# Top-k attention on one core: the selections' transposes and comparison moved to a DMA and to ScalarE

## Chip, core and metric

The kernel runs on one core of a Trainium2 chip. The metric is the device time of one launch in microseconds (us), the median of the runs shown; lower is better.

## What is computed

`x` is 4 x 2048 x 256. After a layer norm, `xn` goes through an attention and a small feed-forward part, and both are added to `x`.

```python
xn = _layernorm(x)
q, k, v = proj(wq, bq), proj(wk, bk), proj(wv, bv)          # 16 heads of 16
k_work, v_work = k[:, :, A:], v[:, :, A:]                    # A = 2048 - 128 = 1920
idx_scores = relu(einsum('bse,bae->bsa', xn @ wqi.T + bqi, xn[:, :A] @ wki.T + bki))
_, top_idx = top_k(idx_scores, 64)                           # of 1920, for each query
scores_assoc = q . k[top_idx] / 4
scores_work  = q . k_work / 4, with the last token's future masked
weights = softmax(concat([scores_assoc, scores_work]))
out = (weights . [v[top_idx], v_work]) @ wo.T + bo
result = x + out + ffn(xn)
```

So each query attends to 64 of the first 1920 keys, picked by an index score of its own, and to the last 128 keys.

## The kernel before

The 8192 tokens are cut into 16 chunks of 512, a chunk into 4 tiles of 128 queries. Four chunks share one batch and its keys.

**Phase one** computes norms, projections, feed-forward and index projections chunk by chunk (16 blocks), and stores them in DRAM. Beside blocks 2 to 15 it already does, in small slots (`EARLY_SLOTS`), the selections of the first four tiles.

**Phase two** is the attention. A chunk is 64 *steps*: 4 groups of 4 heads (quads), and in each 16 key tiles of 128. In step s TensorE (PE) computes the transposed scores of 4 heads into PSUM (L1321, 16 matmuls; two *turns* of two heads each; a ring of three PSUM buffers, so a turn waits until ScalarE has read the turn three before it). For the first 15 key tiles it then adds -1e30 where a query did not select a key: matmuls of `exclude_diag` with `masks` (L1233, `exclude`). ScalarE (ACT) takes the exponential of each turn (L1104), and PE multiplies the exponentials of step s-1 with the values (L1276, `weigh_values`). A quarter of a chunk, 16 steps, is called a tile's stretch here, because in it the selection of one tile of the *next* chunk is worked out:

- VectorE (DVE) finds the 64 largest index scores by 8 pairs of MAX8 and MATCH_REPLACE8 over 128 x 1920 (`topk_op`, L358, L360), which overwrite what was picked with -1. Index scores are 0 or more otherwise. One such operation is issued a step.
- DVE then writes `left_out` = (score >= 0) as bf16 (L364): 1 where a key is left out.
- PE turns `left_out`, 128 queries x 1920 keys, into 15 blocks of 128 x 128 in the PSUM bank `misc` (`fill_mask`, L331), 8 blocks in the step with r = 10 and 7 in that with r = 13 (r is the step's number in the stretch of 16).
- ACT copies them into `masks` of the next chunk (`drain_mask`, L347).

`misc` is one bank, shared by jobs that take turns: norm, turn, proj (output of the chunk before), window (maxima over the last 128 keys, drained by DVE, L288), mask and shift. `misc_jobs` gives each job its step, and a job's fill waits until the job before it is drained. At r = 11 and r = 15 the *pairs* (L1222, drained by ACT, L1086) compute index scores two tiles ahead, through the ring of score buffers.

SyncE (SP) issues in one queue, in order: residual rows, 6 chained loads of the next chunk's queries (each waits for the one before it), the index queries of a tile (L233, twice 32 KB), the output rows, and 12 loads of the shift rows (L269). GpSimd (POOL) loads the next batch's keys and values while the last chunk of a batch and the first of the next are worked on: for each quad 6 loads of keys (L254) and 13 of values (L262), each of which waits for the one before it. The first quad's chain starts when step 15 of the batch's last chunk has used the old keys; PE's `wait_quad` before a quad's first step waits for its chain.

Of the kernel before, what the change touches and what calls it, by code (L numbers as in the profile page):

```python
# [10 lines left out]
P = 128  # L11

TOKENS = BATCH * SEQ
# [64 lines left out]
PAIR_STEPS = (11, 15)  # L78


def misc_jobs():
# [21 lines left out]
MASK_SPLIT = (0, 8, ASSOC_TILES)  # L103
PRO_JOBS = INDEX_LEAD * INDEX_PIECES + MASK_LEAD * 2 + TILES * QUADS + 1


def needed(n, kind, arg):

    if kind in ("norm", "turn", "proj"):
        return n > 0  # L110
    if kind == "mask":
        return TILES * n + arg[0] + MASK_LEAD < TOKENS // P
    return n + 1 < CHUNKS
# [39 lines left out]
def early_slots():  # L153
# [6 lines left out]
    for g in range(MASK_LEAD):  # L160
        first = FIRST_OP + OPS * (g + 1) + 5
        for i in range(2):
            at[first + i] = ("mask", g, i)
        for i in range(INDEX_PIECES):
            at[first + 2 + i] = ("index", g + 2, i)
# [26 lines left out]
class Shared:  # L192


    def __init__(self, nc, ctx, index_qk, values, ident, ident_b):
# [33 lines left out]
        self.topk_step, self.topk_done = sem("topk_step"), sem("topk_done")  # L229

# [94 lines left out]
    def fill_mask(self, pe, count, tile, i):  # L325

        pe.wait_ge(self.misc_drained, count)
        pe.wait_ge(self.topk_done, tile + 1)
        lo, hi = MASK_SPLIT[i], MASK_SPLIT[i + 1]
        for a in range(lo, hi):  # L330
            tr = self.nc.tensor.transpose(self.misc[:, :].bitcast(mybir.dt.bfloat16)[:, (a - lo) * P:(a - lo + 1) * P],  # L331
                                     self.left_out[:, a * P:(a + 1) * P], self.ident_b[:, :])
        tr.then_inc(self.misc_filled, 1)

# [8 lines left out]
    def drain_mask(self, act, count, masks_u, t, i):  # L343

        act.wait_ge(self.misc_filled, count + 1)
        lo, hi = MASK_SPLIT[i], MASK_SPLIT[i + 1]
        self.nc.scalar.copy(masks_u[:, lo:hi, t * P:(t + 1) * P],  # L347
                       self.misc[:, :].bitcast(mybir.dt.bfloat16)[:, 0:(hi - lo) * P].rearrange("p (a s) -> p a s", s=P)).then_inc(self.misc_drained, 1)

    def topk_op(self, dve, tile, p, r, scored_by=None):  # L350

        if r < 2 * (TOPK // 8):
            if r == 0:
                dve.wait_ge(*scored_by)
            else:
                dve.wait_ge(self.topk_step, 2 * (TOPK // 8) * tile + r)
            if r % 2 == 0:
                self.nc.vector.max(self.top8[:, :], self.index_scores[p][:, :]).then_inc(self.topk_step, 1)  # L358
            else:
                self.nc.vector.match_replace(self.index_scores[p][:, :], self.top8[:, :], self.index_scores[p][:, :], -1.0)\  # L360
                    .then_inc(self.topk_step, 1)
# [34 lines left out]
def phase_one(nc, select, x_rows, wq, bq, wk, bk, wv, bv, wo, bo, wqi, bqi, wki, bki, Win, bin_, W1, b1, W2, b2,  # L396
# [18 lines left out]
    with ExitStack() as ctx:  # L415
# [70 lines left out]

        def slot(k, point):
# [18 lines left out]
        def _(sp):  # L506
# [12 lines left out]
            def block_of(k, m, u):  # L519
# [24 lines left out]

                sp.wait_ge(res_ready, k + 1)
# [68 lines left out]
        def _(act):  # L614
# [22 lines left out]
            def beside(k, point):  # L637

                if slot(k, point) in EARLY_SLOTS:
# [3 lines left out]
                    elif kind == "mask":  # L643
                        select.drain_mask(act, pro_job(kind, g, i), select.first_masks, g, i)
# [48 lines left out]
        def _(dve):  # L693
# [72 lines left out]
            def beside(k, point):  # L766

                if 0 <= slot(k, point) - FIRST_OP < TOPK_LEAD * OPS + TOPK_AHEAD:
                    g, r = divmod(slot(k, point) - FIRST_OP, OPS)
                    if r == OPS - 1 and g > 0:  # L770
                        dve.wait_ge(select.misc_filled, pro_job("mask", g - 1, 1) + 1)
# [615 lines left out]
```

## Time and profile before

| | us |
|---|---|
| median of 3 runs | 3175.24 (3168.39 to 3177.43) |
| the profiled execution | 3185.81 |
| its span | 3183.6 |
| PE busy | 3046.9 (96%) |
| VectorE busy | 2698.1 (85%) |
| ScalarE busy | 2447.4 (77%) |
| GpSimd busy | 326.9 (10%) |

The span is what the trace covers; the profiled execution is 2.2 us longer than its span. A busy time is the sum of an engine's own instructions, so engines overlap. Phase two begins at about 470 us and a chunk of it takes 168.5 us.

### The profile page before, as it was taken

To read this page: it belongs to the slowest core of one execution; us is meant where nothing else is said; L and a number is where in the kernel's file an instruction comes from. 1 tells how busy PE (TensorE), PEld (TensorE's weight loads), DVE (VectorE), ACT (ScalarE), POOL (GpSimd) and SP (SyncE) were. 2 spreads that over 40 slices of the span, in tenths; PEclk is the share of its full clock that TensorE was granted. 3 is DMA by queue.
4 is the path that set the end of the run, shared out by engine and by line. 5 is a ranking of instruction groups with operands and counts; after the bars stand their busy time and mean duration, and the time that the engine had idled before them with its cause. 6 is when DMAs were issued, how large, how long until landed. Compare 5 with 4: busy or idle time off the path is not lost.

```text
span 3183.6 us, 97048 instructions
## 1 busy us (share of the span) xinstructions
PE 3046.9 (96%) x44346; PEld 1171.3 (37%) x44346; DVE 2698.1 (85%) x2541; ACT 2447.4 (77%) x2735; POOL 326.9 (10%) x453
## 2 busy tenths in 40 slices
PE   6888988999999999999999999999999999999998
PEld 3444442333333333333333333333333333333333
DVE  4498967999899999999999999999999898999600
ACT  3554557878788888888887878788888888888886
POOL 3332342000000111000000111000001110000000
PEclk9999999999999999999999999999999999999998
DMA  3665454010101241101012131101012311010000
GB/s 115 150 154 138 130 142 65 11 30 4 37 15 38 43 67 40 33 11 27 21 25 45 41 68 27 30 10 32 15 41 44 63 40 33 10 27 13 9 15 8
DMA packets 160000, 148.58 MB, mean 47 GB/s; under 512 B 54388, under 2 KB 149399, under 8 KB 159575
## 3 DMA queue, kind: packets, MB, share of 16 engines
q1 hardware_dynamic: 143318, 108.51, 14.3%
q0 software_dynamic: 14368, 33.38, 5.5%
q8 instruction: 359, 5.88, 0.8%
q14 instruction: 67, 0.54, 0.1%
q10 hardware_dynamic: 1888, 0.28, 0.1%
HBM read 86.26 MB, written 55.05 MB: 44 GB/s over the span
## 4 chain that ended last, share of the span: by engine, by line
PE 51%; DVE 24%; ACT 8%; issue 2%; DVEq 0%; ACTq 0%
PE outs L1276 18%; PE scores L1321 16%; DVE top L358 10%; DVE index_scores L360 8%; PE scores L1233 7%; ACT probs L1104 6%; DVE maxima L288 4%; PE scores L1222 4%; PE misc L1257 2%; ACT masks L347 2%; PE misc L1243 1%; PE misc L331 1%; DVE left_out L364 1%; PE misc L276 1%; PE misc L1249 1%
## 5 line engine op out<-in xcount | busy, mean ns | idle before, releaser
L1104 ACT ACTIVATE probs<-scores 128x1024 f32<-128x1024 f32 x2048 | 1980.1, 1022 | 475.1 <-PE scores L1233 447.8
L358 DVE MAX8 top<-index_scores 128x8 f32<-128x1920 f32 x512 | 1103.8, 2156 | 9.0 <-issue 0.7
L360 DVE MATCH_REPLACE8 index_scores<-top,index_scores 128x1920 f32<-128x1920 f32 x512 | 1096.8, 2142 | 0.0
L1321 PE MATMUL scores<-queries,keys 99*32 99x512 bf16 x16384 | 1081.8, 380 | 14.8 <-issue 14.6
L1276 PE MATMUL outs<-probs,v_sb 128*17 128x512 f32 x8192 | 1079.1, 600 | 9.4 <-ACT heads_out L1077 6.9
L1321 PEld LDWEIGHTS scores<-queries,keys 99*32 99x32 bf16 x16384 | 470.7, 96 | 866.2 <-issue 627.5
L1233 PE MATMUL scores<-masks,exclude_diag 32*32 32x512 bf16 x15360 | 419.5, 386 | 3.3 <-issue 3.3
L1233 PEld LDWEIGHTS scores<-masks,exclude_diag 32*32 32x32 bf16 x15360 | 132.3, 88 | 413.7 <-issue 413.7
L1276 PEld LDWEIGHTS outs<-probs,v_sb 128*17 128x17 f32 x8192 | 137.2, 95 | 262.2 <-issue 121.1
L288 DVE TENSOR_REDUCE maxima<-misc 128x4 f32<-128x512 f32 x256 | 173.7, 678 | 58.5 <-PE misc L276 58.2
L1123 DVE RECIPROCAL inverse<-misc 128x16 f32<-128x16 f32 x64 | 15.9, 249 | 170.1 <-PE misc L1243 170.1
L1222 PE MATMUL scores<-index_k,index_q 64*128 64x480 f32 x464 | 124.8, 615 | 8.3 <-ACT probs L1104 8.3
L262 POOL DMA_DIRECT2D v_sb<-values x182 | 97.2, 536 | 340.8 <-DMA v_sb<-values 286.3
L347 ACT COPY masks<-misc 128x1024 bf16<-128x1024 bf16 (+1 forms) x128 | 123.7, 966 | 1.4 <-PE misc L331 1.3
L891 PE MATMUL bank<-xnT,wT 128*128 128x512 f32 x256 | 118.3, 605 | 0.0
L1086 ACT ACTIVATE index_scores<-scores 128x960 f32<-128x960 f32 x116 | 114.6, 988 | 0.0
L276 PE MATMUL misc<-window_keys,queries 96*128 96x128 bf16 x1024 | 101.9, 222 | 8.5 <-issue 5.8
L238 POOL DMA_DIRECT2D index_k<-index_qk x8 | 4.2, 527 | 1013.3 <-PE scores L1222 1005.0
L254 POOL DMA_DIRECT2D keys<-k_parts x84 | 46.1, 550 | 557.0 <-PE outs L1276 280.5
L331 PE MATMUL misc<-ident_b,left_out 128*128 128x128 bf16 x960 | 76.2, 221 | 27.4 <-DVE maxima L288 18.0
L671 ACT ACTIVATE keys<-sT,b_c,w_c 128x512 f32<-128x512 f32 x128 | 97.4, 820 | 0.0
L276 PEld LDWEIGHTS misc<-window_keys,queries 96*128 96x128 bf16 x1024 | 58.8, 98 | 70.0 <-issue 65.3
(107 smaller groups left out, 1561.8 us busy)
## 6 DMA issues: line engine op xcount, KB each, us to landing
queries<-q_parts SPq DMA_DIRECT2D x96, 256.0 KB, 4.2
keys<-k_parts POOLq DMA_DIRECT2D x84, 256.0 KB, 4.7
q_parts<-parts SPq DMA_DIRECT2D x32, 384.0 KB, 3.3
k_parts<-parts SPq DMA_DIRECT2D x32, 384.0 KB, 2.8
keys<-in_L_attn_x_dram SPq DMA_DIRECT2D x18, 512.0 KB, 4.1
values<-v_out SPq DMA_DIRECT2D x16, 544.0 KB, 5.3
residual<-res SPq DMA_DIRECT2D x16, 512.0 KB, 3.1
y<-residual SPq DMA_DIRECT2D x16, 512.0 KB, 3.8
```

The source lines that it names most:

```text
L276: mm = self.nc.tensor.matmul(self.misc[:, j * WINDOW:(j + 1) * WINDOW], queries[0:STACK, 4 * q + j, t * P:(t + 1) * P], self.window_keys[0 ...
L288: self.nc.vector.reduce_max(self.maxima[:, t, 4 * q:4 * q + 4], self.misc[:, :].rearrange("p (h w) -> p h w", h=4), mybir.AxisListType.X). ...
L347: self.nc.scalar.copy(masks_u[:, lo:hi, t * P:(t + 1) * P], self.misc[:, :].bitcast(mybir.dt.bfloat16)[:, 0:(hi - lo) * P].rearrange("p (a ...
L358: self.nc.vector.max(self.top8[:, :], self.index_scores[p][:, :]).then_inc(self.topk_step, 1)
L360: self.nc.vector.match_replace(self.index_scores[p][:, :], self.top8[:, :], self.index_scores[p][:, :], -1.0)\
L891: mm = nc.tensor.matmul(out_bank(f"{name}{o}")[:, :], wT[:, i, c, o * P:(o + 1) * P], xnT[:, c], start=c == 0, stop=c == CC - 1)
L1086: nc.scalar.activation(select.index_scores[p][:, :].rearrange("p (a c) -> p a c", a=2)[:, :, i * PIECE:(i + 1) * PIECE], scores[:, buf * 2 ...
L1104: nc.scalar.activation(probs[s % 2][:, 2 * h:2 * h + 2], scores[:, buf * 2 * CHUNK:(buf + 1) * 2 * CHUNK] .rearrange("p (a s) -> p a s", a ...
L1222: mm = nc.tensor.matmul(score_bank(turn, half)[:, 0:PIECE], select.index_q[p][rows, :], select.index_k[rows, i * PIECE:(i + 1) * PIECE], s ...
L1233: mm = nc.tensor.matmul(score_bank(turns_before(n, s) + j // 2, j % 2)[to, :], exclude_diag[at, at], masks[u][at, tile, :], start=False, s ...
L1276: mm = nc.tensor.matmul(outs[32 * j:32 * j + V_COLS, :], v_sb[:, q, j, kt * V_COLS:(kt + 1) * V_COLS], probs[s % 2][:, j], start=kt == 0, ...
L1321: mm = nc.tensor.matmul(score_bank(turn, j)[c * BLOCK:(c + 1) * BLOCK, :], keys[0:ROWS, head, at:at + BLOCK], queries[u][0:ROWS, head, :], ...
```

## The change

The comparison leaves VectorE. ScalarE writes `left_out` as Relu(x + 1) of the index scores, with its own instruction at r = 9 of a stretch (`keep_rest`). What was picked is -1 and becomes 0; what was not is 1 or more. The 15 transposes of a tile on PE and the two copies on ScalarE go away; SP issues one transposing DMA from `left_out` straight into `masks` (`turn_mask`). The mask jobs leave the `misc` schedule, and the window jobs are spread over the steps that are free now. SP loads the shift rows ahead of the last tile's transposing DMA. ScalarE overwrites `left_out` only after the tile before has been turned, and PE waits at a chunk's start for all its tiles.

```diff
-    for t in range(TILES):
-        for i, r in enumerate((10, 13)):
-            at[WINDOW_STEPS * t + r] = ("mask", (t, i))
...
-    def fill_mask(self, pe, count, tile, i):
...
-    def drain_mask(self, act, count, masks_u, t, i):
...
+    def turn_mask(self, sp, tile, masks_u):
+
+        sp.wait_ge(self.topk_done, tile + 1)
+        at = tile % TILES * P
+        sp.dma_start(masks_u[:, :, at:at + P], self.left_out[:, :], transpose=True).then_inc(self.masks_turned, 16)
...
-            dve.wait_ge(self.topk_step, 2 * (TOPK // 8) * (tile + 1))
-            self.nc.vector.tensor_scalar(self.left_out[:, :], self.index_scores[p][:, :], 0.0, None, mybir.AluOpType.is_ge)\
-                .then_inc(self.topk_done, 1)
+    def keep_rest(self, act, tile):
+
+        act.wait_ge(self.topk_step, 2 * (TOPK // 8) * (tile + 1))
+        if tile > 0:
+            act.wait_ge(self.masks_turned, 16 * tile)
+        self.nc.scalar.activation(self.left_out[:, :], self.index_scores[tile % 2][:, :], mybir.ActivationFunctionType.Relu,
+                                  bias=1.0).then_inc(self.topk_done, 1)
...
+        TURNS = (8, 10, 12, 14)
+
+        KEEP_SLOTS = [FIRST_OP + OPS * (g + 1) + 6 for g in range(MASK_LEAD)]
...
+                if k in TURNS:
+                    select.turn_mask(sp, TURNS.index(k), select.first_masks)
...
+                        tile = TILES * n + t + MASK_LEAD
+                        if t == TILES - 1 and n + 1 < CHUNKS:
+                            sp.wait_ge(shift_split, n + 2)
+                            select.load_shift(sp, queries[1 - u], shift_loaded[1 - u])
+                        if tile < TOKENS // P:
+                            if t == 0:
+                                sp.wait_ge(scored, turns_before(n, 0))
+                            select.turn_mask(sp, tile, masks[1 - u])
...
-                        if s in JOBS[n]:
-                            pos, kind, arg = JOBS[n][s]
-                            if kind == "mask":
-                                select.drain_mask(act, jobs_before(n) + pos, masks[1 - u], *arg)
+                        t, r = divmod(s, WINDOW_STEPS)
+                        tile = TILES * n + t + MASK_LEAD
+                        if r == KEEP_STEP and tile < TOKENS // P:
+                            select.keep_rest(act, tile)
...
+                    pe.wait_ge(select.masks_turned, 16 * TILES * (n + 1))
```

ScalarE's instructions around the selection of one tile in phase two, first before, from the exponentials of r = 9 to those of r = 14 (`probs<-scores` is the exponential of one turn, `index_scores<-scores` drains a pair):

```order
L1104 ACTIVATE probs<-scores 128x1024 [waits probs_used,scored]
L1104 ACTIVATE probs<-scores 128x1024 [waits scored]
L1104 ACTIVATE probs<-scores 128x1024 [waits probs_used,scored]
L1104 ACTIVATE probs<-scores 128x1024 [waits scored]
L347 COPY masks<-misc 128x8x128 [waits misc_filled]
L1104 ACTIVATE probs<-scores 128x1024 [waits probs_used,scored]
L1104 ACTIVATE probs<-scores 128x1024 [waits scored]
L1086 ACTIVATE index_scores<-scores 128x2x480 [waits topk_done,scored]
L1104 ACTIVATE probs<-scores 128x1024 [waits probs_used,scored]
L1104 ACTIVATE probs<-scores 128x1024 [waits scored]
L1104 ACTIVATE probs<-scores 128x1024 [waits probs_used,scored]
L1104 ACTIVATE probs<-scores 128x1024 [waits scored]
```

and in the changed kernel, from r = 9 to r = 12:

```order
L1098 ACTIVATE probs<-scores 128x1024 [waits probs_used,scored]
L1098 ACTIVATE probs<-scores 128x1024 [waits scored]
L350 ACTIVATE left_out<-index_scores 128x1920 [waits masks_turned,topk_step]
L1098 ACTIVATE probs<-scores 128x1024 [waits probs_used,scored]
L1098 ACTIVATE probs<-scores 128x1024 [waits scored]
L1098 ACTIVATE probs<-scores 128x1024 [waits probs_used,scored]
L1098 ACTIVATE probs<-scores 128x1024 [waits scored]
L1080 ACTIVATE index_scores<-scores 128x2x480 [waits topk_done,scored]
L1098 ACTIVATE probs<-scores 128x1024 [waits probs_used,scored]
L1098 ACTIVATE probs<-scores 128x1024 [waits scored]
```

Two copies, behind the exponentials of r = 10 and r = 13, have become one instruction over 1920 columns behind those of r = 9, and nothing stands between the exponentials of r = 10 and r = 11.

SP's queue in a chunk of phase two, before, from the first index queries to the shift rows:

```order
L233 DMA index_q<-index_qk 64x128 [waits scored]
L233 DMA index_q<-index_qk 64x128
L1036 DMA out_dram<-y 128x4x256 [waits misc_drained]
L233 DMA index_q<-index_qk 64x128 [waits scored]
L233 DMA index_q<-index_qk 64x128
```

and in the changed kernel, from the same place to the chunk's end:

```order
L227 DMA index_q<-index_qk 64x128 [waits scored]
L227 DMA index_q<-index_qk 64x128
L331 DMA_TRANSPOSE masks<-left_out 128x15x128 [waits topk_done,scored]
L1033 DMA out_dram<-y 128x4x256 [waits misc_drained]
L227 DMA index_q<-index_qk 64x128 [waits scored]
L227 DMA index_q<-index_qk 64x128
L331 DMA_TRANSPOSE masks<-left_out 128x15x128 [waits topk_done]
L227 DMA index_q<-index_qk 64x128 [waits scored]
L227 DMA index_q<-index_qk 64x128
L331 DMA_TRANSPOSE masks<-left_out 128x15x128 [waits topk_done]
L227 DMA index_q<-index_qk 64x128 [waits scored]
L227 DMA index_q<-index_qk 64x128
```

A DMA_TRANSPOSE, which waits for ScalarE's instruction (`topk_done`), now stands behind each tile's index queries; the fourth of a chunk stands behind the 12 shift rows, last before the next chunk.

## Rows read from the trace of the kernel before

**Rows 1.** Windows, one chunk of phase two (window, its us, busy us, clock, DMA share, GB/s)
```profile
1325.00:1493.50 168.50, 166.20 (x2710) 61.14 (x2694) 157.91 (x132) 139.21 (x148) 0.00 (x0) 1.00 0.09 20
```
**Rows 2.** Timeline of PE, jobs and plain steps (start, us, line)
```profile
1178.85 0.66 PE L1249 MATMUL misc<-ident,normed 128*128 128x128 f32 x4
...
1265.28 0.40 PE L276 MATMUL misc<-window_keys,queries 96*128 96x128 bf16 x4
...
1308.03 0.62 PE L331 MATMUL misc<-ident_b,left_out 128*128 128x128 bf16 x8
1308.58 1.05 PE L1276 MATMUL outs<-probs,v_sb 128*17 128x512 f32 x8
...
1314.88 1.05 PE L1321 MATMUL scores<-queries,keys 99*32 99x512 bf16 x16
1315.86 0.43 PE L1233 MATMUL scores<-masks,exclude_diag 32*32 32x512 bf16 x16
1316.23 0.56 PE L331 MATMUL misc<-ident_b,left_out 128*128 128x128 bf16 x7
```
**Rows 3.** Timeline of ACT, exponentials of r = 9, 10 and 12
```profile
1305.93 1.94 ACT L1104 ACTIVATE probs<-scores 128x1024 f32<-128x1024 f32 x2 [0.28 <-PE scores L1233]
1308.14 1.94 ACT L1104 ACTIVATE probs<-scores 128x1024 f32<-128x1024 f32 x2 [0.28 <-PE scores L1233]
...
1314.13 1.94 ACT L1104 ACTIVATE probs<-scores 128x1024 f32<-128x1024 f32 x2 [0.42 <-PE scores L1233]
```
**Rows 4.** Waits, who waited for whom (us in total, times, longest)
```profile
PE misc L331 <- DVE maxima L288: 18.0, 30, 0.6
```
**Rows 5.** Groups by line (out<-in, count, busy us, mean ns, idle before)
```profile
L671 ACT ACTIVATE keys<-sT,b_c,w_c 128x512 f32<-128x512 f32 x128 | 97.4, 820 | 0.0
L1077 ACT ACTIVATE heads_out<-outs 128x512 f32<-128x512 f32 x64 | 38.6, 603 | 7.1 <-PE outs L1276 7.1
L1104 ACT ACTIVATE probs<-scores 128x1024 f32<-128x1024 f32 x2048 | 1980.1, 1022 | 475.1 <-PE scores L1233 447.8 <-PE scores L1321 23.7
L364 DVE TENSOR_SCALAR left_out<-index_scores 128x1920 bf16<-128x1920 f32 x64 | 74.2, 1160 | 6.5
```
**Rows 6.** Waits of DVE in phase one, 190 to 430 us, the longest
```profile
DVE keys L784 <- ACT squares L665: 12.3, 7, 2.8
```
**Rows 7.** Timeline of PE, first scores of a new batch's last quad, three boundaries
```profile
1283.71 1.05 PE L1321 MATMUL scores<-queries,keys 99*32 99x512 bf16 x16
...
1958.60 1.05 PE L1321 MATMUL scores<-queries,keys 99*32 99x512 bf16 x16
...
2634.86 1.90 PE L1321 MATMUL scores<-queries,keys 99*32 99x512 bf16 x16 [2.35 <-issue]
```
**Rows 8.** Timeline of POOL, that quad's last load, the same boundaries
```profile
1279.31 0.57 POOL L262 DMA_DIRECT2D v_sb<-values  x1 [1.54 <-DMA v_sb<-values]
...
1955.26 0.57 POOL L262 DMA_DIRECT2D v_sb<-values  x1 [1.58 <-DMA v_sb<-values]
...
2632.72 0.57 POOL L262 DMA_DIRECT2D v_sb<-values  x1 [1.68 <-DMA v_sb<-values]
```
**Rows 9.** Windows, six key loads of a quad: alone, and twice beside SP's query loads
```profile
1093.96:1123.66 29.70, 28.51 (x479) 10.04 (x471) 28.26 (x20) 25.20 (x28) 3.06 (x8) 1.00 0.31 57
1155.38:1189.55 34.17, 34.17 (x552) 13.56 (x544) 30.46 (x30) 27.35 (x29) 3.62 (x8) 1.00 0.73 96
2509.39:2541.85 32.46, 32.46 (x523) 12.76 (x519) 30.59 (x29) 24.43 (x27) 3.88 (x6) 1.00 0.59 93
```
**Rows 10.** DMA: SP's queue (packets, MB, share), two issues (KB, us to landing)
```profile
q1 hardware_dynamic: 143318, 108.51, 14.3%
queries<-shift_parts SPq DMA_DIRECT2D x192, 4.0 KB, 1.8
q_parts<-parts SPq DMA_DIRECT2D x32, 384.0 KB, 3.3
```
**Rows 11.** Timeline of PE, the next chunk's first scores
```profile
1323.78 1.05 PE L1321 MATMUL scores<-queries,keys 99*32 99x512 bf16 x16
```

More of the change, by code:

```diff
@@ L78 @@
 PAIR_STEPS = (11, 15)
+KEEP_STEP = 9
 def misc_jobs():
@@ L161, in early_slots @@
         first = FIRST_OP + OPS * (g + 1) + 5
-        for i in range(2):
-            at[first + i] = ("mask", g, i)
         for i in range(INDEX_PIECES):
@@ L229, in __init__ @@
         self.topk_step, self.topk_done = sem("topk_step"), sem("topk_done")
+        self.masks_turned = sem("masks_turned")
     def load_index_q(self, sp, tile, p):
@@ L323, in fill_index @@
                          start=True, stop=True).then_inc(self.misc_filled, 1)
-    def fill_mask(self, pe, count, tile, i):
[L327 to L333, printed above, removed]
     def drain_index(self, act, count, tile, p, i):
@@ new lines, in turn_mask @@
+    def turn_mask(self, sp, tile, masks_u):
+        sp.wait_ge(self.topk_done, tile + 1)
+        at = tile % TILES * P
+        sp.dma_start(masks_u[:, :, at:at + P], self.left_out[:, :], transpose=True).then_inc(self.masks_turned, 16)
+    def topk_op(self, dve, tile, p, r, scored_by=None):
+        if r == 0:
+            dve.wait_ge(*scored_by)
+        if tile > 0 or r > 0:
+            dve.wait_ge(self.topk_step, 2 * (TOPK // 8) * tile + r)
+        if r % 2 == 0:
+            self.nc.vector.max(self.top8[:, :], self.index_scores[p][:, :]).then_inc(self.topk_step, 1)
+        else:
+            self.nc.vector.match_replace(self.index_scores[p][:, :], self.top8[:, :], self.index_scores[p][:, :], -1.0)\
+                .then_inc(self.topk_step, 1)
@@ L637, in beside @@
             def beside(k, point):
+                if slot(k, point) in KEEP_SLOTS:
+                    select.keep_rest(act, KEEP_SLOTS.index(slot(k, point)))
                 if slot(k, point) in EARLY_SLOTS:
@@ L769, in beside @@
                     g, r = divmod(slot(k, point) - FIRST_OP, OPS)
-                    if r == OPS - 1 and g > 0:
-                        dve.wait_ge(select.misc_filled, pro_job("mask", g - 1, 1) + 1)
-                    select.topk_op(dve, g, g % 2, r, (select.misc_drained, pro_job("index", g, 3) + 1))
+                    if r < OPS - 1:
+                        select.topk_op(dve, g, g % 2, r, (select.misc_drained, pro_job("index", g, 3) + 1))
             def block_of(k, m, u):
@@ L860, in beside @@
                         select.fill_index(pe, pro_job(kind, g, i), g, g % 2, i, 1)
-                    elif kind == "mask":
-                        select.fill_mask(pe, pro_job(kind, g, i), g, i)
                     elif kind == "window":
@@ L1189, in _ @@
                         select.topk_op(dve, tile, p, r, scored_by)
-                        if r == WINDOW_STEPS - 1:
-                            if t > 0:
-                                dve.wait_ge(misc_filled, jobs_before(n) + job_position(n, "mask", (t - 1, 1)) + 1)
-                            elif n > 0:
-                                dve.wait_ge(misc_filled, jobs_before(n - 1) + job_position(n - 1, "mask", (TILES - 1, 1)) + 1)
-                            else:
-                                dve.wait_ge(misc_filled, pro_job("mask", MASK_LEAD - 1, 1) + 1)
-                            select.topk_op(dve, tile, p, r + 1)
             last = jobs_before(CHUNKS)
@@ L1330, in _ @@
                             count = jobs_before(n) + pos
-                            if kind == "mask":
-                                select.fill_mask(pe, count, TILES * n + arg[0] + MASK_LEAD, arg[1])
-                            elif kind == "window":
+                            if kind == "window":
                                 if arg == (0, 0):
```

24 lines of the change are left out of this document (1 added, 23 removed).

## The prediction

> **What bounds the kernel now.** I first read the window over a whole chunk of phase two, since 2700 of the 3184 us are 16 such chunks. PE is busy 166.2 of 168.5 us and VectorE 157.9; ScalarE's 139.2 look comfortable, and the DMA share is 0.09 [rows 1]. PE's busy time counts overlapping ends, so I went on to the timelines. In a plain step ScalarE's two exponentials take 1.94 us and then it waits 0.28 us for PE: a step lasts 2.21 us (1305.93 to 1308.14), and PE has no gap in it [rows 2, 3]. So PE sets the pace, with ScalarE only 0.28 us behind it in every plain step. Third, the waits: PE's mask job waits for VectorE's maxima 30 times, 18.0 us in all [rows 4]. Last, the three batch boundaries. There GpSimd's chain of loads for the new batch's last quad ends just before PE needs it. Its last load is issued at 1279.31, 1955.26 and 2632.72; at the third boundary PE stands still 2.35 us and goes on at 2634.86, so such a load needs 2.14 us from issue to use [rows 7, 8]. The slack is therefore 1283.71 - 1281.45 = 2.3 us at the first boundary, 1958.60 - 1957.40 = 1.2 us at the second and none at the third.
>
> **What leaves PE.** A tile's 8 transposes hold the step up by 1308.58 - 1308.03 = 0.55 us. That is their row's 0.62 us less 0.07 us under the next instruction, so the 7 others (0.56) cost 0.49 us: 1.04 us a tile [rows 2]. Phase two has 60 such tiles (15 chunks of 4): 62.4 us. With the mask job go its 18.0 us of waiting [rows 4]; the window jobs move by a step or so and I leave their waits as they are. Together 80.4 us.
>
> **What ScalarE's new instruction costs PE.** The trace has no ScalarE instruction over 1920 columns. From 603 ns at 512 columns and 1022 at 1024 each column costs 0.818 ns, so 1920 take 603 + 1408 x 0.818 = 1755 ns. The row with an SBUF source and per-partition operands takes 820 ns at 512, 217 more, which gives 1.97 us [rows 5]. Bounds 1.75 and 1.97; I take 1.90, nearer to the SBUF row since this instruction reads SBUF too. Two instructions in a row overlap by 2 x 1.02 - 1.94 = 0.10 us, so it fills 1.80 us. The exponentials of r = 10 then start 1.80 - 0.28 = 1.52 us late. PE can go on meanwhile only as far as the ring lets it: the second half of the next scores needs the buffer of the first exponential. In a plain step it starts at 1314.88 + 0.49 = 1315.37, while that exponential ends at 1314.13 + 0.97 = 1315.10: 0.27 us of margin [rows 2, 3]. PE thus loses 1.52 - 0.27 = 1.25 us. Where a window job (0.40 - 0.07 = 0.33 us) stands at r = 10, in the second and third tile, it loses 0.92; in the first, where a turn job of 0.59 us stands at r = 9, it loses 0.66 [rows 2]. A chunk: 1.25 + 2 x 0.92 + 0.66 = 3.75 us, 15 chunks 56 us. The pair at r = 11 then waits some 0.15 us more, since it needs the second exponential of r = 10, 0.96 us after the first, and PE's work until there is 0.49 + 0.36 us: 60 x 0.15 = 9 us. The copies that go away give nothing back: they stood behind job steps that PE had lengthened itself. So the steady gain is 80 - 56 - 9 = **15 us**, 1.0 us a chunk. The sign of this term hangs on a stall of 1.1 us a tile against a saving of 1.3.
>
> On VectorE, 1.16 us a tile go [rows 5]. In phase two it is not the last to be waited for, which makes that worth nothing beyond the 18 us. In phase one it hardly waits between 190 and 430 us, the longest entry being 12.3 us in seven waits [rows 6]; there the four comparisons, 1.07 us each without overlap, should give **4 us**.
>
> There is a page that speaks against moving the comparison. The Trainium skill, ScalarE: Activation LUTs, Rules for kernel authors, puts relu and additions on VectorE. The trace agrees as far as it can: VectorE's form took 1.16 us against an expected 1.90. By busy time the move loses; by the chain it only counts where it falls.
>
> **What the DMA costs.** The trace has no transposing DMA, so I bound one of 128 x 1920 in bf16, 480 KB. Below: 384 KB of stores land in 3.3 us [rows 10]. Above: SP's queue takes 0.143 x 16 x 3183.6 / 143318 = 50.8 ns a packet. Cut into pieces of 256 bytes, 480 KB are 1920 pieces and 6.1 us over 16 engines; of 128 bytes 12.2, of 64 bytes 24.4; the landing of a tiny transfer adds 1.8 us [rows 10]. I take 8 us, between the two nearest of these. It must be done before PE's wait at the chunk's start. For a chunk's last tile the time is: exponentials of r = 9 done at 1305.93 + 1.94 = 1307.87, ScalarE's instruction to 1309.67; next chunk's scores at 1323.78, less 1.04 of transposes, plus 1.40 of new stall [rows 3, 11]. That leaves **14.5 us**, so 8 are hidden. The other three tiles have a chunk. SP's own queue has room: the shift rows are issued before r = 9 of the last tile, and the next queue entries belong to the next chunk.
>
> It also meets GpSimd's chains at the boundaries. Six key loads take 29.70 us alone and 34.17 and 32.46 beside SP's six query loads of 256 KB [rows 9]: 3.6 us for 1536 KB on average, so 1.13 us for 480 KB. Between the start of the first quad's chain and the first use of the last quad lie 1.5 chunks, with six transposes: 6.8 us. Bounds 0 and, at the 128-byte pieces, 3.4 us each (the delay was 4.47 us for 0.73 x 34.17 - 0.31 x 29.70 = 15.7 us of engine time, a ratio of 0.28). The chain doesn't shrink with PE's gain of 1.5 us in that stretch either. So the boundaries stall by 6.8 + 1.5 less the slack: 6.0, 7.1 and 8.3 us, together **21 us**.
>
> Sum: -15 - 4 + 21 = +2 us on the profiled execution's 3185.8. That execution stands 10.6 us above the median shown, 3175.24; the difference carries over, so I forecast 3177 us, no measurable change (about 0.3%, 9.5 us, is what a measurement of this kernel can tell).
>
> **Rivals.** *Faster:* transposes hardly touch GpSimd's chain (the steady DMA share is 0.09 [rows 1], and the chain is mostly latency), and ScalarE's instruction takes 1.75 us. The steady gain is then 15 + 9 = 24 us, the boundaries stall 0.1, 1.2 and 2.4 us: -24 - 4 + 4 = -24, 3151 us. Against it: rows 9 show that traffic of SP does slow that chain.
>
> *Slower, a late transpose:* the mechanism is PE's wait for `masks_turned` at each chunk's start. It decides from a DMA of 14.5 us on. At 20 us it costs 5.5 x 15 = 82 us: 3259. For it: pieces between 128 and 64 bytes give 14 to 26 us. Against it: 384 KB of stores land in 3.3 us [rows 10]. The Trainium skill, VectorE: DVE Perf Modes, The three transpose paths, lists 1309 ns for one 128 x 128 block by DMA; taken 15 times that is an estimate of 19.6 us, on this rival's side. Another page, Advanced Engine Details and Errata, X-Bar Transpose (TRN2), has transposing DMAs as fast as regular ones, which would be the low end.
>
> *Slower, the chain:* the DMA is under 14.5 us but keeps the 16 engines busy for 12: 3.4 us for each of 18 meetings instead of 1.13, 41 us more, 3218.
>
> **How the numbers follow.** My own case gets 0.45 (no change 0.27, slower 0.12, faster 0.06, since both the stall per tile and the boundary are uncertain by 10 us), the faster rival 0.28 (0.24 faster, 0.04 no change), the late transpose 0.17, the chain 0.10. Faster 0.30, no change 0.31, slower 0.39. The range goes from 3148, just under the faster rival, to 3262, just over the late transpose at 20 us; outside stay pieces of 64 bytes, and a ScalarE instruction behind which PE does not stall.
>
> **What would show each step.** Transposes gone and PE's L331 waits with them; ScalarE's instruction between 1.75 and 1.97 us, and behind it a PE wait for the exponentials of about 1.1 us, 60 times; a plain chunk of 167.5 us against 168.5; a landing of the DMA near 8 us and no wait for it at chunk starts; waits of 6 to 8 us at the last quads of the three boundaries. I am wrong if chunk starts show a wait, if PE does not stall behind r = 9, or if the boundaries stay as they are.

## The result and the profile after

| | before | changed |
|---|---|---|
| median of 20 runs, us | 3175.53 | 3156.62 |
| range, us | 3168.39 to 3183.54 | 3145.07 to 3167.77 |
| profiled execution, its span, us | 3185.81, 3183.6 | 3157.25, 3155.4 |

The ratio is 0.9938, 95% interval 0.9927 to 0.9948: the change makes the kernel **0.6% faster, by 19 us**. The forecast was no measurable change, 3177 us. The two profiled executions differ by 28.6 us, 10 more than the medians, because the one of before stood 10 us above its median. This matters below.

Busy times and the chain of waits, from the page of the changed kernel:

```profile
PE 2990.0 (95%) x43386; PEld 1109.3 (35%) x43386; DVE 2632.2 (83%) x2477; ACT 2443.6 (77%) x2671; POOL 323.3 (10%) x453
...
PE 71%; ACT 9%; issue 5%; DVE 0%; DVEq 0%; ACTq 0%
```

ScalarE's busy time is what it was (2447.4 before), since its new instruction weighs nearly as much as the copies that went (115.6 and 123.7 us). The window over one chunk of phase two, from one shift job to the next (window, its us, busy us, clock, DMA share, GB/s):

```profile
765.76:932.32 166.56, 162.70 (x2645) 57.41 (x2635) 153.84 (x128) 138.95 (x144) 4.40 (x8) 1.00 0.17 37
```

A plain chunk takes 166.56 us. Before, it took 168.43 by the same marks ([rows 1] show a window of 168.50 over one); two shift jobs of the kernel before:

```profile
1460.60 0.43 PE L282 MATMUL misc<-ident,maxima 128*64 128x128 f32 x2
...
1629.02 0.43 PE L282 MATMUL misc<-ident,maxima 128*64 128x128 f32 x2
```

The next rows are the groups of the new instruction and of the scores, and then ScalarE's and PE's timelines at r = 9 and 10 of one tile:

```profile
L1307 PE MATMUL scores<-queries,keys 99*32 99x512 bf16 x16384 | 1096.7, 381 | 68.1 <-ACT probs L1098 41.7
...
L350 ACT ACTIVATE left_out<-index_scores 128x1920 bf16<-128x1920 f32 x64 | 115.6, 1806 | 0.0
```
```profile
1453.35 1.94 ACT L1098 ACTIVATE probs<-scores 128x1024 f32<-128x1024 f32 x2 [0.27 <-PE scores L1218]
1455.17 1.81 ACT L350 ACTIVATE left_out<-index_scores 128x1920 bf16<-128x1920 f32 x1
1456.86 1.94 ACT L1098 ACTIVATE probs<-scores 128x1024 f32<-128x1024 f32 x2
```
```profile
1456.31 0.62 PE L1307 MATMUL scores<-queries,keys 99*32 99x512 bf16 x8
1457.94 0.62 PE L1307 MATMUL scores<-queries,keys 99*32 99x512 bf16 x8 [1.01 <-ACT probs L1098]
```

The reader is to see one step here. ScalarE writes `left_out` in 1.81 us. The next exponentials start at 1456.86, where a plain step of 2.21 us would have had them at 1455.56 (1453.35 + 2.21): 1.30 us late. PE does the first half of the next scores, then stands 1.01 us for a buffer of the ring. This happens four times a chunk, with 1.01 us in one tile, 0.68 in two and 0.42 in one, together 2.79 us; 41.7 us in all.

The boundaries: first scores of the new batch's last quad on PE, and GpSimd's last load for it.

```profile
1262.98 1.90 PE L1307 MATMUL scores<-queries,keys 99*32 99x512 bf16 x16 [5.83 <-issue]
...
1936.41 1.90 PE L1307 MATMUL scores<-queries,keys 99*32 99x512 bf16 x16 [5.40 <-issue]
...
2609.91 1.90 PE L1307 MATMUL scores<-queries,keys 99*32 99x512 bf16 x16 [5.60 <-issue]
```
```profile
1260.91 0.57 POOL L256 DMA_DIRECT2D v_sb<-values  x1 [1.66 <-DMA v_sb<-values]
```

Where [rows 7] show stalls of 0, 0 and 2.35 us, there are now 5.4 to 5.8 us at all three. The scores go on 2.07 us after the last load's issue, as before (2.14). From shift job to shift job, the chunks with a boundary take 174.18, 173.24 and 174.98 us, 22.7 us over three plain ones; before they took 4.8 us over (168.43, 169.60, 172.02 against 168.43).

The transposing DMA (packets, MB and share of SP's hardware queue; the issue, and us to landing):

```profile
q1 hardware_dynamic: 268246, 139.97, 20.0%
...
masks<-left_out SPq DMA_TRANSPOSE x64, 4.2
```

It lands in 4.2 us, the median and half of the 8 taken; the longest landing is 8.1 us in phase two and 13.4 in phase one. The queue has 124928 packets more than in [rows 10], 1952 for each of 64 DMAs, so of about 256 bytes. No chunk's first scores wait for it.

**Where the difference lies.** Phase two's first scores start at 456.64 us instead of 470.35: -13.7. From there to the end it is 2698.8 instead of 2713.3, -14.5, of which the boundaries are +18.0 and the rest -32.5. The sum forecast -4, +21 and -15. First scores of phase two, before and changed:

```profile
470.35 1.90 PE L1321 MATMUL scores<-queries,keys 99*32 99x512 bf16 x16 [6.21 <-issue]
```
```profile
456.64 1.90 PE L1307 MATMUL scores<-queries,keys 99*32 99x512 bf16 x16 [6.07 <-issue]
```

### The profile page after: what moved, and what is told of

Same layout as the page of the kernel before. It is cut to its first block, busy times and chain, and to the rows that moved or that the text cites. A ratio compares the mean times of both kernels' runs of the same rounds, so it can differ in the third digit from the quotient of the medians.

```text
span 3155.4 us, 95014 instructions
## 1 busy us (share of the span) xinstructions
PE 2990.0 (95%) x43386; PEld 1109.3 (35%) x43386; DVE 2632.2 (83%) x2477; ACT 2443.6 (77%) x2671; POOL 323.3 (10%) x453
## 4 chain that ended last, share of the span: by engine, by line
PE 71%; ACT 9%; issue 5%; DVE 0%; DVEq 0%; ACTq 0%
PE outs L1261 26%; PE scores L1307 25%; PE scores L1218 10%; ACT probs L1098 6%; PE scores L1207 4%; ACT left_out L350 3%; PE misc L270 2%; PE misc L1242 2%; PE misc L1228 1%; PE misc L1234 0%; ACT heads_out L1071 0%; PE misc L276 0%; DVE normed L1119 0%; DVE heads_out L1127 0%; DVE y L1134 0%
## 5 line engine op out<-in xcount | busy, mean ns | idle before, releaser
L1307 PE MATMUL scores<-queries,keys 99*32 99x512 bf16 x16384 | 1096.7, 381 | 68.1 <-ACT probs L1098 41.7
L1307 PEld LDWEIGHTS scores<-queries,keys 99*32 99x32 bf16 x16384 | 464.0, 96 | 939.6 <-issue 654.6
L350 ACT ACTIVATE left_out<-index_scores 128x1920 bf16<-128x1920 f32 x64 | 115.6, 1806 | 0.0
L1134 DVE TENSOR_TENSOR y<-misc,y 128x512 f32<-128x512 f32 x32 | 22.1, 692 | 77.7 <-PE misc L1242 77.7
## 6 DMA issues: line engine op xcount, KB each, us to landing
queries<-q_parts SPq DMA_DIRECT2D x96, 256.0 KB, 4.2
keys<-k_parts POOLq DMA_DIRECT2D x84, 256.0 KB, 4.7
```

The source lines that it names most:

```text
L350: self.nc.scalar.activation(self.left_out[:, :], self.index_scores[tile % 2][:, :], mybir.ActivationFunctionType.Relu, bias=1.0).then_inc( ...
L1307: mm = nc.tensor.matmul(score_bank(turn, j)[c * BLOCK:(c + 1) * BLOCK, :], keys[0:ROWS, head, at:at + BLOCK], queries[u][0:ROWS, head, :], ...
```

## The experiments

Each kernel was run on the same chip as the kernel before, in five rounds. Ratios are to that one. "Phase two starts" is PE's first scores in the profiled execution; a plain chunk is the distance between two shift jobs.

### The comparison back on VectorE, the transposing DMA kept

```diff
-    def keep_rest(self, act, tile):
+    def keep_rest(self, dve, tile):
...
-        self.nc.scalar.activation(self.left_out[:, :], self.index_scores[tile % 2][:, :], mybir.ActivationFunctionType.Relu,
-                                  bias=1.0).then_inc(self.topk_done, 1)
+        self.nc.vector.tensor_scalar(self.left_out[:, :], self.index_scores[tile % 2][:, :], 0.0, None, mybir.AluOpType.is_ge)\
+            .then_inc(self.topk_done, 1)
```

It stands behind the tile's last MATCH_REPLACE8, as before.

> The transposing DMA alone: the comparison is back on VectorE, as in the kernel before. My theory (ScalarE's instruction at r = 9 costs PE 2.8 us a chunk; phase one gains from PE's mask jobs, not from the comparison): a plain chunk of 163.5 to 165 us against 166.6 in the changed kernel (VectorE's 40.6 us a tile then binds in the two middle tiles, so not all of the 2.8 comes back), phase two starts near 461 us (470.4 before, 456.6 changed), and the last quads of the three boundaries stall 8 us or more each. In all 3130 to 3145 us. Rival (VectorE's relief is what makes the change faster): a plain chunk stays at 166.6 or above, phase two starts at 466 to 470, 3165 us or more.

Measured: 3113.78 us, ratio 0.9812 (0.9798 to 0.9825). A plain chunk takes 162.65 us, phase two starts at 453.02. All three are under what was expected: the direction held, the sizes missed. The window over one plain chunk:

```profile
1414.75:1577.40 162.65, 161.68 (x2650) 57.70 (x2634) 157.88 (x133) 132.60 (x140) 4.41 (x8) 1.00 0.18 38
```

So the DMA in place of transposes and copies saves 168.43 - 162.65 = **5.78 us a chunk**, and ScalarE's instruction takes back 166.56 - 162.65 = **3.91**. VectorE does the comparison at no visible price, though it is then busy for 157.88 of 162.65 us. The 3.91 us are more than the 2.79 that stand in the waits. Set side by side, step by step, the two kernels show where the rest is. The matmuls with the values before and behind the step r = 10 of one tile, in the changed kernel and then here:

```profile
1455.44 1.05 PE L1261 MATMUL outs<-probs,v_sb 128*17 128x512 f32 x8
...
1459.95 1.05 PE L1261 MATMUL outs<-probs,v_sb 128*17 128x512 f32 x8
```
```profile
1430.61 1.05 PE L1259 MATMUL outs<-probs,v_sb 128*17 128x512 f32 x8
...
1433.83 1.05 PE L1259 MATMUL outs<-probs,v_sb 128*17 128x512 f32 x8
```

The step takes 4.51 us there and 3.22 here: 1.29 us for a wait of 1.01. In the other three tiles the same step takes 3.92, 4.18 and 4.18 us against 3.22, so 0.70, 0.96 and 0.96. Together that is 3.91 us, and every other step is alike within 0.01 us. A wait's row understates the stall by 0.13 us, because the row ahead of it is drawn 0.62 us long where the next matmuls would follow after 0.49. The last 0.15 us a tile come behind the wait in the same step, where the pair stands.

The boundaries now cost 9.5, 14.2 and 18.9 us over a plain chunk, more than in the changed kernel. PE needs the last quad 239.7 us after the chain's start, where the changed kernel needs it after 245.5 to 245.9: about 6 us of it. The rest is the chain itself, 245.8, 249.8 and 255.0 us here against 249.3, 248.9 and 249.5; what makes it so uneven stays open.

### The comparison on ScalarE, transposes and copies kept

```diff
+    def keep_rest(self, act, tile, turned=None):
+
+        act.wait_ge(self.topk_step, 2 * (TOPK // 8) * (tile + 1))
+        if turned is not None:
+            act.wait_ge(self.misc_filled, turned)
+        self.nc.scalar.activation(self.left_out[:, :], self.index_scores[tile % 2][:, :], mybir.ActivationFunctionType.Relu,
+                                  bias=1.0).then_inc(self.topk_done, 1)
```

> The comparison on ScalarE alone, transposes on PE and copies on ScalarE as before. My theory: PE stalls 0.4 to 1.0 us behind each of ScalarE's instructions and wins back only the 0.6 us of waits for the maxima twice a chunk: a plain chunk of 169.5 to 170.5 us against 168.4 before, phase two starts at 465 to 469 us, in all 3185 to 3200 us. Rival (VectorE's relief is what pays): a chunk under 168.4 and a time under 3170 us.

Measured: 3247.91 us, ratio 1.0232 (1.0214 to 1.0250); a plain chunk of 172.46 us, phase two from 475.93. The size missed, and the waits say why:

```profile
PE misc L331 <- ACT left_out L368: 94.7, 64, 5.2
```

The mask job at r = 10 follows ScalarE's instruction so closely that PE waits for it with its whole queue behind it, 1.0 to 1.6 us a tile. The two halves of the change nearly add up: -5.78 with the DMA alone, +4.03 with ScalarE alone, -1.87 with both. That is a likeness of sizes: here PE waits for `left_out` itself, in the changed kernel for a buffer of the ring. Moving the comparison is a loss whichever way the mask is turned.

### No chain between GpSimd's loads

Two kernels, the changed one and the one before, in which GpSimd issues a quad's 19 loads without waiting:

```diff
-                        select.load_keys(pool, k_parts, b, q, keys_loaded[q], landed)
-                        select.load_values(pool, b, q, keys_loaded[q], landed)
+                        select.load_keys(pool, k_parts, b, q, keys_loaded[q])
+                        select.load_values(pool, b, q, keys_loaded[q])
```

> The changed kernel with GpSimd's waits between the loads of one quad taken out (the first load of a quad still waits for the old keys to be used, PE still waits for the whole quad). My theory (the 7.6, 6.7 and 8.4 us by which the boundary chunks are longer come from that chain alone): all three boundary chunks at 166.6 us, 23 us less in all, 3130 to 3137 us. Rival (the 16 DMA engines are short there because of the transposes): the boundaries keep at least half of their stall, 3145 us or more.

> The kernel before with the same waits taken out. My theory: its boundary chunks lose only the 0.2, 1.2 and 3.6 us that they have over 168.4, so 5 us, 3168 to 3172 us; the changed kernel's lead over it then grows from 19 to about 36 us. Rival (the change's gain at the boundaries is limited by something else): the lead stays near 19 us.

Measured: 3206.09 us, ratio 1.0099 (1.0084 to 1.0115), and 3241.09 us, ratio 1.0208 (1.0194 to 1.0222). Both expectations failed, by 70 us each. Plain chunks stayed at 166.6, but the two chunks around each boundary of the changed kernel took 174.6 to 183.0 us. PE's timeline inside one of them:

```profile
1025.50 0.42 PE L1218 MATMUL scores<-masks,exclude_diag 32*32 32x512 bf16 x12
1030.44 0.61 PE L1218 MATMUL scores<-masks,exclude_diag 32*32 32x512 bf16 x4 [4.52 <-issue]
```

Of 16 matmuls that wait for nothing in the program, 12 were issued, and the other four 4.5 us later. In that stretch (1024 to 1031 us) the trace's DMA view has (packets, MB, share of the 16 engines):

```profile
q0 software_dynamic: 552, 0.81, 78.8%
q8 instruction: 1, 0.02, 1.1%
```

So PE stands in the middle of a group while GpSimd's loads fill the DMA engines, and one packet of an instruction queue falls into that time. That PE's own instructions came late fits this, but it is not shown: such packets come all the time (four from 1000 to 1040 us, five from 1400 to 1440, where nothing is loaded), and no run separates it from another cause. The transposing DMA is not the cause, since the kernel before, without it, loses as much. What is shown is that the chain of waits does a job: it keeps the loads from piling up.

The kernel before has such gaps itself, at the one place where its loads are not chained. GpSimd issues the first batch's keys and values without waits, and beside them PE stands still in the middle of a group (PE and GpSimd in the kernel before):

```profile
498.47 0.40 PE L1233 MATMUL scores<-masks,exclude_diag 32*32 32x512 bf16 x4
502.13 0.64 PE L1233 MATMUL scores<-masks,exclude_diag 32*32 32x512 bf16 x12 [3.27 <-issue]
```
```profile
488.63 6.85 POOL L262 DMA_DIRECT2D v_sb<-values  x13
```

All fourteen profiles have two of these gaps, of 1.4 to 4.6 us, within the first 40 us of phase two.

### Every second load waits

```diff
-            if before is not None and n > 0:
+            if before is not None and n > 0 and n % 2 == 0:
                 queue.wait_ge(loaded, before + 16 * n)
...
-            if before is not None:
+            if before is not None and i % 2 == 0:
                 queue.wait_ge(loaded, before + 16 * (len(PAIRS) + i))
```

On the version with VectorE's comparison, on the changed kernel, and on the kernel before:

> The version with VectorE's comparison and the transposing DMA (3113.8 us alone), with GpSimd waiting only before every second load of a batch's keys and values, so two are on the way at a time. Theory (chain): its three boundary chunks stood 9.5, 14.2 and 18.9 us over the plain 162.65 because the chain of single loads took 245 us; two at a time take it to under 220 us, the last quad is there in time, and the boundary chunks fall to 163 to 166: 3072 to 3082 us in all, plain chunk 162.6. Rival (burst): two loads at a time already make TensorE stand still in the middle of groups of matmuls as the unchained loads did (3 to 6 us each); then such gaps appear around the boundaries and the time stays at 3100 or above.

> The changed kernel with the same edit of GpSimd's waits. Theory (chain): its boundary chunks of 174.2, 173.2 and 175.0 us fall to 167 to 170, the plain chunk stays at 166.56: 3134 to 3143 us. If the stalls of 5.4 to 5.8 us at the last quad are something else than the chain, they stay and the time is 3153 to 3160. Rival (burst): mid-group gaps, 3160 or above.

> The kernel before with GpSimd's waits before every second load. Its boundary chunks stood 0.2, 1.2 and 3.6 us over the plain 168.43. If the chain was all but in time there, as the trace of before reads, this gives back 3 to 6 us: 3169 to 3174 us, a fiftieth of nothing that the eye sees without the other edits. Rival: more on the way at once disturbs the transfers of SP's queue or TensorE, and the time goes up by 3 or more.

| | time, us | ratio (interval) | chain of a batch, us | boundaries over a plain chunk, us |
|---|---|---|---|---|
| VectorE's comparison | 3072.98 | 0.9676 (0.9664 to 0.9689) | 171 to 176, was 246 to 255 | 0.0, 0.0, 0.2 |
| changed | 3133.02 | 0.9859 (0.9844 to 0.9873) | 173 to 175, was 249 | 0.0, 0.0, 0.0 |
| before | 3176.96 | 0.9999 (0.9990 to 1.0008) | 170 to 175, was 244 to 249 | 0.0, 0.9, 0.1 |

The first two came as the chain theory had it (the second 1 us under its range): the boundary stalls are gone, no gap stands in the middle of a group at a boundary, and the plain chunks are unchanged. The changed kernel gains 23.6 us, the 22.7 that its trace shows at the boundaries. Its runs also draw together, to 3130.28 to 3133.78 us from 3145.07 to 3167.77, as if the boundary wait was what varied. With four runs that is not shown, and the version with VectorE's comparison lay within 4.1 us with the longest boundary waits of all. The third missed: the kernel before gains nothing. Its chain was probably about in time: in another profile of that chain (the last experiment below) the boundaries stand 1.9 us over plain chunks, not the 4.8 of the first profile.

### Every fourth load waits

The same edit with `% 4` on the changed kernel.

> The changed kernel with GpSimd waiting before every fourth load of a batch's keys and values. With waits before every second load it took 3133.0 us and no gap in the middle of a group of matmuls; with no waits 3206.1 us and gaps of 3 to 6 us. If the gaps are a matter of how much one queue has on the way, four at a time lie between: a few gaps of 1 to 5 us around each boundary, 3135 to 3170 us. If only the whole burst does it: no gap and 3131 to 3135.

Measured: 3147.35 us, ratio 0.9916 (0.9901 to 0.9931), 14 us slower than with pairs although the chain takes only 158 to 163 us. The group of the mask matmuls, with the idle time before them (total, then by releaser), in this kernel and, second, with no chain at all; with pairs the same row has 0.0:

```profile
L1218 PE MATMUL scores<-masks,exclude_diag 32*32 32x512 bf16 x15360 | 421.2, 386 | 9.0 <-issue 9.0
```
```profile
L1218 PE MATMUL scores<-masks,exclude_diag 32*32 32x512 bf16 x15360 | 423.1, 388 | 23.4 <-issue 23.4
```

0.0, 9.0 and 23.4 us with two, four and all loads on the way: the gaps grow with the number in flight. (The two gaps at the start of phase two fall into other groups in these kernels.)

### Every transposing DMA issued twice

```diff
+        sp.wait_ge(self.masks_turned, 32 * tile + 16)
+        sp.dma_start(masks_u[:, :, at:at + P], self.left_out[:, :], transpose=True).then_inc(self.masks_turned, 16)
```

> The changed kernel with every tile's transposing DMA issued a second time after the first has landed (same data to the same place). Theory: one transposing DMA takes 0.8 us of the chain of loads at a boundary, so six more stretch it by 5 us and each of the three boundary chunks by 5: 3170 to 3175 us in all, plain chunks 166.56 as before. Rival: the DMAs are free to the chain, and the 5 us by which the chain grew come from other transfers: then under 1 us a boundary and 3155 to 3159. Rival 2: the second DMA makes the left_out of the tile free too late or holds the matmuls up: then the plain chunks grow too.

Measured: 3179.18 us, 22.6 over the changed kernel (ratio 0.9999, 0.9980 to 1.0017). Plain chunks stay at 166.57, with one exception of 170.24 (the chunk in which the second batch change's loads begin). The three chains grow from 249.3, 248.9 and 249.5 us to 256.0, 258.8 and 254.3, by 4.8 to 9.9 and on average 7.2 us for six DMAs more, **1.2 us each**. The time is above what was expected (3170 to 3175 us, with 0.8 us for each).

### ScalarE's instruction in two halves

```diff
-                        if r == KEEP_STEP and tile < TOKENS // P:
-                            select.keep_rest(act, tile)
+                        if r in (KEEP_STEP, KEEP_STEP + 1) and tile < TOKENS // P:
+                            select.keep_rest(act, tile, (r - KEEP_STEP,))
```

where the last argument names the half of 960 columns. Alone, and with the waits before every second load:

> The changed kernel with ScalarE's Relu(x + 1) of phase two cut in two halves of 960 columns, one at r = 9 and one at r = 10. Theory: a whole one takes 1.81 us and makes the next exponentials 1.3 us late, more than the ring of score buffers forgives, so TensorE waits 0.4 to 1.0 us a tile (2.8 us a chunk); a half takes about 0.95 us and makes them 0.45 us late, most of which the margin of 0.27 us covers: stalls of 0.1 to 0.3 us twice a tile, a chunk of 164.5 to 165.8. At the three boundaries GpSimd's chain sets the end and gives back 2 to 4 us each: 3125 to 3145 us. Rival: the stall is not the length of the one instruction but ScalarE's whole work in the stretch, so that two halves with their fixed costs cost as much or more: a chunk of 166.5 to 167.5, 3155 to 3170 us.

> The changed kernel with ScalarE's instruction in two halves (3131.2 us alone) and GpSimd's waits before every second load (3133.0 us alone). The plain chunk is 164.73 us and the three boundary chunks, which stood 12.1, 7.4 and 5.4 us over it, fall to it: 3104 to 3110 us. It stays some 32 us above the version with VectorE's comparison (3073.0 us), 2.08 us for each of 15 chunks: then the comparison's place on ScalarE costs even when it is cut in two.

Measured: 3131.18 us, ratio 0.9855 (0.9837 to 0.9873), and 3103.49 us, ratio 0.9769 (0.9755 to 0.9782), the first within its range and the second 0.5 us under it. A plain chunk takes 164.73 us, and PE's waits behind the exponentials fall from 41.7 us to 4.0:

```profile
L352 ACT ACTIVATE left_out<-index_scores 128x960 bf16<-128x960 f32 x128 | 129.1, 1012 | 0.0
```

Two halves take 2.02 us where the whole took 1.81, and yet they cost PE less, because each is in part covered by the ring's margin. (The row of 4.0 us understates what is left: by the chunks the stall falls from 3.91 to 2.08 us a chunk, so from 59 to 31 us in all.) What ScalarE adds within one step, not its total, made the stall. Still 164.73 is 2.08 us over the chunk with VectorE's comparison, and the best such version is 30 us behind.

### The kernel before, its mask jobs in phase one spaced

```diff
-            at[first + i] = ("mask", g, i)
+            at[first + 2 * i] = ("mask", g, i)
...
-            at[first + 2 + i] = ("index", g + 2, i)
+            at[first + 3 + i] = ("index", g + 2, i)
```

> The kernel before with one change in phase one: the second half of a tile's transposes stands two slots after the first half, not one, and the tile's four index jobs one slot later. Theory: phase one lost 9.1 us (3.1, 3.8, 2.2) because TensorE's second half waited in its queue for ScalarE's copy of the first; a free slot between them takes most of this away. Phase two then begins 7 to 10 us earlier (460 to 464 against 470), and the rest is as before: 3165 to 3169 us. Rival: those waits cover for others in phase one (VectorE's operations, ScalarE's activations), which come in their place: phase two at 468 to 471 and no change.

Measured: 3169.00 us, ratio 0.9977 (0.9968 to 0.9986); phase two starts at 457.22, earlier than expected. The same row of PE's waits in phase one, first in the kernel before, then here:

```profile
PE misc L331 <- ACT masks L347: 9.1, 3, 3.8
```
```profile
PE misc L331 <- ACT masks L347: 3.4, 2, 2.1
```

With one slot between the halves most of the wait is gone, and the time with it: 7.3 us by the ratio. The row shrank by 5.7 us; the other 1.6 us stand in no row of waits. No other wait took its place: two that the first profile lacks (1.1 and 1.0 us) stand in the profile of the kernel before with waits before every second load too (1.2 and 0.9).

## Why the prediction was wrong

The chain of reasons was the right one in its outline, and three terms of its sum were mis-sized; since they were large and of both signs, the forecast of no measurable change came out wrong. Its rival "faster" (3151 us) was nearest in time, but not by its mechanism: the chain of loads was hit, and ScalarE's instruction took 1.81 us, not 1.75.

**Steady part, -15 forecast, -32 measured.** This is the largest miss, and it is a difference of two large numbers that were off by 7 and 11%. Transposes, copies and their waits were put at 80.4 / 15 = 5.36 us a chunk and are worth 5.78: in the step times the transposes give about 4.2, as forecast, and the rest 1.5 instead of 1.2. ScalarE's instruction was put at (56 + 9) / 15 = 4.33 us and costs 3.91. The net is 1.87 a chunk where 1.0 stood; over 15 chunks that is 13 us of the 17.5. The rest lies in chunks that were not plain before (the second took 170.25 us, now 166.57) and in the first and last chunk.

Of ScalarE's term the structure held: a late exponential, less the ring's margin, less a job in the step, and 0.15 us for the pair. With the pair, stalls of 1.40, 1.07, 1.07 and 0.81 us were forecast by tile, and the steps show 1.29, 0.96, 0.96 and 0.70, each 0.11 under. Two errors of the working partly cancel in that:

- The exponentials are 1.30 us late and not 1.52. The instruction took 1.81 us, and 1.90 was chosen between the bounds of 1.75 and 1.97. It also overlaps at both its ends by 0.12 us (1455.17 against 1453.35 + 1.94, and 1456.86 against 1455.17 + 1.81), where one overlap of 0.10 was counted.
- The ring's margin is 0.16 us and not 0.27. PE goes on 0.11 us after the exponential that it waits for has ended (1457.94 against 1456.86 + 0.97), where the working let it go on at once.

The prediction had itself said that the sign of this term hung on 1.1 us against 1.3.

**Phase one, -4 forecast, about -11 measured.** The step by which the four comparisons should give 4 us in phase one looked at VectorE alone. PE's waits there had the row of 9.1 us shown above, the mask job's second half waiting for ScalarE's copy of the first, and it was left out of the sum, which counted PE's transposes and their waits in phase two only. Spacing the halves moved the start of phase two to 457 us and took 7.3 us off the time. All nine comparable profiles say the same of the size: the code of before starts phase two at 470.35, 465.51 and 464.10 us (mean 466.7), that of the change at 456.64, 458.18, 456.27 and 452.25 (mean 455.8), and the DMA with VectorE's comparison at 453.0 twice. So the comparison did not need to leave VectorE for that. Whether ScalarE's instruction costs something in phase one too is not shown: the 3 us between the last two lie within the spread of the four profiles.

**Boundaries, +21 forecast, +18 to +24 measured.** The mechanism held, and the sum came out near by luck. Over what the kernel before lost there, the three boundary chunks grew by 7.6, 5.5 and 4.8 us, where 6.0, 7.1 and 8.3 were forecast. Three things differ:

- The chains grew by 5.0, 2.3 and 0.4 us, not by 6.8 each. So the 1.13 us for a transposing DMA on the chain, by the ratio from six query loads, was too much for the change itself, whose six cost 2.6 us on average. Doubled, they cost 1.2 each. Over the three kernels without the DMA and the three with it whose loads wait one by one, the chains take 244.2 and 248.9 us on average, 0.8 us a DMA.
- The faster chunks bring PE to the last quad 3.0 to 4.4 us earlier, not 1.5.
- The sum put nothing for what follows a stall. PE stood 5.83, 5.40 and 5.60 us, and the chunks are 7.6, 6.7 and 8.4 over plain ones: 1.3 to 2.8 us each went in matmuls that ran slower behind the stall.

**The late transpose** (0.17) did not happen. The DMA lands in 4.2 us; 8 was taken, and with 8.1 us at the longest in phase two the deadline of 14.5 was not near. The Trainium skill, VectorE: DVE Perf Modes, The three transpose paths, gives 1309 ns for a block, which led to the estimate of 19.6 us for 15; measured, the whole takes 4.2, so blocks do not add up. The Trainium skill, Advanced Engine Details and Errata, X-Bar Transpose (TRN2), has such DMAs as fast as regular ones, and the trace agrees: 384 KB land in 3.3 us [rows 10], 480 KB in 4.2.

**Relu on ScalarE.** ScalarE's instruction costs 3.91 us a chunk that VectorE's comparison does not, and by the ratios (0.9812 and 0.9938) the version without it is 40 us faster. By that, the rule of the Trainium skill, ScalarE: Activation LUTs, Rules for kernel authors, that relu belongs on VectorE, was right here, in the version with the DMA too.

The parts nearly add up on the medians: -32.5 in the steady part, -10.8 in phase one (466.7 to 455.8) and +23.9 at the boundaries (the 23.6 us that waits before every second load give the changed kernel, and the 0.3 that the same edit costs before) make -19.4, and 3156.62 - 3175.53 is -18.9. Where no boundary costs anything, with waits before every second load, the changed kernel is 43.9 us under the one before (3133.02 and 3176.96), and the first two parts make 43.3. The first profile of before held 10 us that most executions do not have, part in phase one (470.35 against 464 and 465) and part at the boundaries; that is why the profiled pair differs by 28.6.

## What to carry to other kernels

Judge the parts of a change apart: here one half was worth 60 us, the other cost 40, and a queue of chained loads had stood so near its deadline that it took a third share. When a gain is a difference of two large terms, an error of a tenth in each decides the sign, so forecast a wider middle or find a second row for each. Before an engine's work is moved, read the waits of the stretches that seem secondary as well: a line of 9 us in three waits was worth 7 us, and the argument looked at four operations that it put at 4. Take a stall from the distance between steps, not from the wait's row alone: here the row had 0.28 us of 1.29 too little.

If the main loop gets faster, look at what is chained by latency and feeds it. Two loads in flight in place of one took 75 us off a chain of 250 and, with the comparison left on VectorE, made the best version: 3072.98 us, 3.2% under the kernel before. Four in flight gave part of the gain back in the changed kernel, and all 19 more than all of it.

## What the runs showed of the hardware

- A transposing DMA from SBUF to SBUF, 128 x 1920 in bf16, lands in 4.2 us (median of 64, 4.1 to 13.4) and moves 1952 packets.
- Beside loads of GpSimd's queue that are not held back PE stands still inside a group of independent matmuls, mostly 2 to 6 us at a time and 7.2 at the most: 0.0, 9.0 and 23.4 us before the mask matmuls with two, four and all 19 loads in flight. Why is not shown.
- After PE had stood 5.83 us, 16 score matmuls took 1.90 us where they otherwise take 1.05. The granted clock of the next 3 us shows why: 0.50, the lower of the two levels of 1.2 and 2.4 GHz, where a plain chunk has 1.00. In the 7 us behind them it is 0.90, a mean over both:

```profile
1263.00:1266.00 3.00, 3.00 (x36) 0.78 (x40) 1.79 (x1) 0.49 (x1) 0.00 (x0) 0.50 0.00 0
1266.00:1273.00 7.00, 7.00 (x120) 2.13 (x112) 0.00 (x0) 5.84 (x7) 0.00 (x0) 0.90 0.01 2
```

- Two ScalarE instructions of 960 columns, one in each of two steps (2 x 1.01 us), disturb the matmuls less than one of 1920 (1.81 us): 2.08 us a chunk against 3.91.
